# Gated cross-attention with a mixture of experts: the shared MLP one chunk later, and token stage and experts in one block

## The chip, the cores and the metric

The kernel runs on one core of a Trainium2 chip. The metric is device time in microseconds (us) for one launch, the median of the runs; lower is better. A profile of one execution gives the start and duration of the instructions on TensorE (PE; PEld is its weight load), VectorE (DVE), ScalarE (ACT), GpSimd (POOL) and of the transfers that SyncE (SP) issues.

## The reference

The input x has 32 batches of 100 tokens with 256 values. The first half adds gated cross-attention to it; the change does not touch that half. The second half normalises each token, routes it to 2 of 16 experts, and adds a shared MLP and the weighted outputs of the two experts:

```python
x = x + tanh(g_xattn[0]) * xattn(layernorm(x), ctx_1024, ctx_1024, ...)
h = layernorm(x)                                  # 3200 tokens x 256
probs = softmax(h @ router_w + router_b)          # 16 experts
vals, idx = top_k(probs, 2); vals = vals / (sum(vals) + 1e-9)
pos = cumsum of the one-hot choices, minus 1      # the token's place in its expert's rows
mlp(t) = (silu(t @ wg) * (t @ wu)) @ wd           # hidden size 352
routed = sum over 2 of vals * mlp_e(h) where pos < 500, else 0
x = x + tanh(g_ffn[0]) * (h + mlp_shared(h) + routed)
```

An expert takes at most 500 rows, so `pos` depends on all earlier tokens.

## The kernel before

The kernel is a row of blocks, each with a program for every engine: setup, attention, the token stage (`tokens`) and the experts (`experts`). Each engine runs its own program in order, and waits on semaphores. A block begins when the one before has ended on all engines.

The token stage cuts the 32 batches into 8 chunks of 4 (`NC = 8`, 400 tokens). For a chunk c the parts are, by their names in the code:

- ACT `gelu(c)`; DVE `statistics(c)` (adds the attention output to x, then mean and variance); POOL `rstd(c)`; DVE `normalise(c)` (writes h) and `base(c)`; ACT `keep(c)` (copies h into the rows that will be scattered).
- PE `transposes(c)` of h into a PSUM bank pair; ACT `take(c)` copies them to `hT`; PE `logits(c)`.
- Routing: DVE `below_max(c)`, ACT exp, DVE `choose(c)` (the two best experts, ends with `chosen`), PE `positions(c)` (counts earlier tokens of the same expert; it waits for `chosen`), DVE `place(c)` (the row numbers and weights, ends with `routed`), POOL `scatter(c)` (8 indirect transfers that write the chunk's rows to the experts' rows in HBM).
- Shared MLP, in three slices f of the hidden size: PE `gate_up(c, f)`, ACT `silu(c, f)`, DVE `hidden(c, f)`; then PE `down(c, 0)` and `down(c, 1)`, DVE `add(c, 0)` and `add(c, 1)`. There is one `down` bank, so a `down` waits for the `add` before it.

Step c of an engine's loop works on normalisation of chunk c (`lead`) and on routing and shared MLP of chunk c-1 (`trail`). Steps 0 and 1, and 6 to 8, are written out; steps 2 to 5 are a hardware loop. On PE the order in a step is `gate_up(c-1, 0..2)`, `down(c-2, 1)`, `transposes(c)`, `down(c-1, 0)`, `positions(c-1)`, `logits(c)`. On DVE it is `below_max(c-1)`, `hidden(c-1, 0)`, `statistics(c)`, `hidden(c-1, 1)`, `normalise(c)`, `hidden(c-1, 2)`, `add(c-2, 1)`, `choose(c-1)`, `base(c)`, `add(c-1, 0)`, `place(c-1)`. On ACT: `silu(c-1, 0)`, exp, `silu(c-1, 1)`, `silu(c-1, 2)`, `take(c)`, `gelu(c+1)`, `keep(c)`; each change among silu, exp and gelu has a table load ahead of it. POOL runs `rstd(c)` and then `scatter(c-2)`, and after the last scatter it waits until all have landed.

The experts stage loops over 16 experts: SP loads an expert's 500 rows and, later, the weights of the next but one; PE transposes the rows, then `gate_up` and `down`; POOL scatters the results into `out` by indirect transfers that add. The rows of expert 0 are loaded at the start of the block.

Of the kernel before, what the change touches and what calls it, by code (L numbers as in the profile page):

```python
# [4 lines left out]
F32 = mybir.dt.float32  # L5
# [11 lines left out]
KT = 3  # L17
# [1044 lines left out]
def tokens(nc, ins, m, out):  # L1062
# [7 lines left out]
    with ExitStack() as ctx:  # L1070
        def sb(name, shape, dt=F32):
            return ctx.enter_context(nc.sbuf_tensor(name, shape, dt))

        def pair(name, shape, dt=F32):
            return [sb(f"{name}{s}", shape, dt) for s in range(2)]

        def psum(name, shape):
            return ctx.enter_context(nc.psum_tensor(name, shape, F32))

        def sem(name):  # L1080
            return ctx.enter_context(nc.semaphore(name))

        st = sb("h_stats", [LQ, CB, 6])
        carrier = sb("h_carrier", [1, 1])
        mv = pair("h_mean_var", [LQ, CB, 2])
        var = pair("h_var_eps", [LQ, CB])
        rs = pair("h_rstd", [LQ, CB])
        h = pair("h_chunk", [LQ, CB, D])
        hT = pair("h_T", [128, KH, CN])
        ge = pair("gelu", [LQ, CB, D])  # L1090
        h2 = sb("h2", [LQ, B, D + 2])

        lg = sb("logits", [LQ, CB, E])
        top = sb("logit_max", [LQ, CB])
        below = sb("logits_minus_max", [LQ, CB, E])
        ex = sb("logits_exp", [LQ, CB, E])
        total = sb("exp_sum", [LQ, CB])
        pr = sb("router_probs", [LQ, CB, E])
        v8 = sb("best_values", [LQ, CB, 8])
        i8 = sb("best_experts", [LQ, CB, 8], U32)  # L1100
        idx = sb("experts2", [LQ, 2, CB])
        oh = sb("one_hot", [LQ, 2, CB, E])
        chosen = sb("chosen", [LQ, CB, E], BF16)
        extra = sb("chosen_sum", [LQ, E])
        run = pair("chosen_before", [LQ, E])
        run_b = sb("chosen_before_bf", [LQ, E], BF16)
        at = sb("positions_at", [LQ, 2, CB, E])
        pos = sb("position", [LQ, 2, CB])
        within = sb("within", [LQ, 2, CB])
        slot = sb("slot", [LQ, 2, CB])  # L1110
        far = sb("far", [LQ, 2, CB])
        inverse = sb("exp_sum_inv", [LQ, CB])
        den, den_eps, den_inv = (sb(f"weight_sum{n}", [LQ, CB]) for n in ("", "_eps", "_inv"))
        wn = sb("weight_norm", [LQ, 2, CB])

        wg, wu, wd = mlp_weights(nc, ctx, "shared")
        sg = pair("shared_silu", [128, CN])
        hid = pair("shared_hidden", [128, NF, CN])
# [7 lines left out]
        lpart, ppart = tp[0][0:LQ, CN:CN + CB * E], pp[0:LQ, 0:CB * E]  # L1126

        w_loaded = sem("shared_loaded")
        gelu_done, x1_done = sem("gelu_done"), sem("x1_done")
        bn_done, stats_done, rstd_step = sem("h_bn_done"), sem("h_stats_done"), sem("h_rstd_step")  # L1130
        h_done, base_done, h_kept = sem("h_done"), sem("base_done"), sem("h_kept")
        t_done, t_emptied, logits_done = sem("h_t_done"), sem("h_t_emptied"), sem("logits_done")
        r, below_done, exp_done = sem("route_step"), sem("below_max_done"), sem("router_exp_done")
        chosen_done, counted, routed = sem("chosen_done"), sem("counted"), sem("routed")
        scattered = sem("scattered")
        gu_done, silu_done, hid_done = sem("gate_up_done"), sem("silu_done"), sem("hidden_done")
        down_done, added = sem("down_done"), sem("shared_added")

        def batches(t, c):
            return t[:, bass.ds(c * CB, CB), 0:D]  # L1140

        def batch(t, c, j):
            return t[:, bass.ds(c * CB + j, 1), 0:D].rearrange("p o d -> p (o d)")

        def over_chunks(eng, step):
# [9 lines left out]
        def after_first(c, n=1):  # L1155
            return not (isinstance(c, int) and c < n)

        with nc.Block() as block:

            @block.sync  # L1160
            def _(sp):
                load_mlp(sp, (wg, wu, wd), ins["sw_gate"], ins["sw_up"], ins["sw_down"], w_loaded)
                for e in range(2):
                    load_expert(sp, ins, m, e, e)
                sp.wait_ge(w_loaded, 16 * MLP_LOADS)
                for c in range(NC):

                    sp.wait_ge(added, 2 * c + 2)
                    sp.dma_start(out[c * CB:(c + 1) * CB, :, :].rearrange("b t d -> t b d"),
                                 m.x[:, c * CB:(c + 1) * CB, :]).then_inc(m.base_stored, 16)  # L1170

            @block.vector
            def _(dve):
                def statistics(c, s):

                    dve.wait_ge(gelu_done, c + 1)
                    nc.vector.scalar_tensor_tensor(batches(m.x, c), ge[s][:, :, :], m.tanh[0:LQ, 0:1],
                                                   batches(m.x, c), ALU.mult, ALU.add).then_inc(x1_done, 1)
                    dve.wait_ge(x1_done, c + 1)
                    nc.vector.memset(carrier[:, :], 0.0)  # L1180
                    for j in range(CB):
                        last = nc.vector.bn_stats(st[:, j, :], batch(m.x, c, j))
                    last.then_inc(bn_done, 1)
                    dve.wait_ge(bn_done, c + 1)
                    nc.vector.memset(carrier[:, :], 0.0)
                    for j in range(CB):
                        last = nc.vector.bn_aggr(mv[s][:, j, :], st[:, j, :])
                    last.then_inc(stats_done, 1)

                def normalise(c, s):  # L1190
                    dve.wait_ge(rstd_step, 2 * c + 2)
                    if after_first(c, 2):

                        dve.wait_ge(t_done, c - 1)
                        dve.wait_ge(h_kept, c - 1)
                    for j in range(CB):
                        last = nc.vector.tensor_scalar(h[s][:, j, :], batch(m.x, c, j), mv[s][:, j, 0:1],
                                                       rs[s][:, j:j + 1], ALU.subtract, ALU.mult)
                    last.then_inc(h_done, 1)

                def base(c, s):
                    dve.wait_ge(h_done, c + 1)
                    nc.vector.scalar_tensor_tensor(batches(m.x, c), h[s][:, :, :], m.tanh[0:LQ, 1:2],
                                                   batches(m.x, c), ALU.mult, ALU.add).then_inc(base_done, 1)

                def wide(t):
                    return t.unsqueeze(2).to_broadcast([LQ, CB, E])

                STEPS = 18

                def then(c, i, ins_, carry=False):

                    ins_.then_inc(r, 1)
                    dve.wait_ge(r, STEPS * c + i)
                    if carry:
                        nc.vector.memset(carrier[:, :], 0.0)

                def below_max(c):
                    dve.wait_ge(logits_done, c + 1)
                    then(c, 1, nc.vector.tensor_tensor(lg[:, :, :], lpart.rearrange("p (j e) -> p j e", e=E),  # L1220
                                                       m.br[:, :].unsqueeze(1).to_broadcast([LQ, CB, E]), ALU.add))
                    then(c, 2, nc.vector.reduce_max(top[:, :], lg[:, :, :], axis=X))
                    nc.vector.tensor_tensor(below[:, :, :], lg[:, :, :], wide(top[:, :]), ALU.subtract
                                            ).then_inc(below_done, 1)
# [581 lines left out]
```

## Time and the profile before

| what | us |
|---|---|
| median of 3 runs (lowest, highest) | 1175.68 (1174.93, 1179.72) |
| the profiled execution's own time | 1170.57 |
| its span, first to last instruction | 1168.8 |
| token stage, first instruction to the first transpose of expert 0 | 709.84 to 880.79 |
| experts, from there to the end | 880.79 to 1168.8 |

In the rows further down a time is microseconds from the span's start. A line such as L1403 is a line of the kernel printed above. "x4" says how many instructions a row merges; a duration of a merged row reaches from the first start to the last end. The bracket at the end of a row is idle time of the engine just ahead of it, and what ended it.

### The profile page before, as it was taken

Reading aid. Unit: us, or ns where it says so; the run is one execution under the profiler, and the core shown is the slowest. Engines: PE = TensorE matmul, PEld = TensorE weight load, DVE = VectorE, ACT = ScalarE, POOL = GpSimd, SP = SyncE. Lnnn points to the kernel's source line nnn. Section 1 sums busy time; section 2 is a strip of 40 time slices with the busy share of each in tenths; the row PEclk is TensorE's granted clock in tenths of the full one; section 3 lists DMA queues with packets and bytes.
Section 4 is the critical chain, followed back from the end, with each engine's and each line's share of the span. In section 5 each row is a group of like instructions: output and inputs, shape, how many; then the busy total and the mean of one; then the engine's idle time right before and its main releaser. Section 6 shows DMA issues by size and latency. Waiting matters only on the chain. (4 is left out here: it accounts for less than half of the span.)

```text
span 1168.8 us, 21730 instructions
## 1 busy us (share of the span) xinstructions
PE 1035.9 (89%) x7608; PEld 701.1 (60%) x7608; DVE 673.8 (58%) x1985; ACT 603.3 (52%) x1128; POOL 718.5 (61%) x967
## 2 busy tenths in 40 slices
PE   1799999999999999999999864999938999999994
PEld 0567677667767766767777643656624556555562
DVE  3677777878787777878787732888821222212221
ACT  0677676777777676777777533667501111111110
POOL 3558687777868677777868641355640564555455
PEclk8899999999999999999999995999987999999998
DMA  6211111111111111211111003122111444455432
GB/s 181 56 51 44 23 55 38 41 36 51 45 33 45 39 46 31 55 40 34 45 48 30 13 1 114 32 61 63 50 50 46 109 111 112 97 127 124 103 84 20
DMA packets 73182, 69.71 MB, mean 60 GB/s; under 512 B 29416, under 2 KB 64128, under 8 KB 73082
## 3 DMA queue, kind: packets, MB, share of 16 engines
q1 hardware_dynamic: 40928, 59.73, 17.4%
q0 software_dynamic: 30720, 7.92, 4.8%
q8 instruction: 59, 0.97, 0.3%
q10 hardware_dynamic: 1434, 0.75, 0.3%
q14 instruction: 41, 0.34, 0.1%
HBM read 43.02 MB, written 26.33 MB: 59 GB/s over the span
## 5 line engine op out<-in xcount | busy, mean ns | idle before, releaser
L573 DVE TENSOR_REDUCE score_max<-max_ring 100x1 f32<-100x361 f32 x512 | 267.3, 529 | 129.6 <-PE max_ring L870 123.4
L716 ACT ACTIVATE probs<-scores 120x800 f32<-120x800 f32 (+1 forms) x192 | 160.7, 837 | 57.5 <-PE scores L894 53.4
L421 POOL TENSOR_TENSOR q_block_lo<-minus_max_T,half_rows_bf 64x400 bf16<-64x400 bf16 x128 | 108.8, 850 | 121.4 <-ACT minus_max_T L743 114.0
L870 PE MATMUL max_ring<-k_hi_and_lo,q_block_hi 128*100 128x361 bf16 x512 | 164.3, 326 | 5.8 <-DVE score_max L573 5.7
L1686 ACT ACTIVATE expert_silu<-expert_gate_psum 128x500 f32<-128x500 f32 (+1 forms) x48 | 28.1, 586 | 221.4 <-PE expert_up_psum L1641 221.4
L1603 POOL DMA_INDIRECT out<-y,output_row x64 | 126.8, 1981 | 25.4 <-issue 25.4
L1717 DVE TENSOR_TENSOR expert_hidden<-expert_silu,expert_up_psum 128x500 f32<-128x500 f32 (+1 forms) x48 | 32.4, 674 | 186.4 <-ACT expert_silu L1686 186.4
L890 PE MATMUL scores<-q_block_hi,k_hi_and_lo 128*120 128x400 bf16 (+1 forms) x384 | 132.5, 345 | 0.0
L894 PE MATMUL scores<-q_block_lo,k_hi_and_ones 128*120 128x400 bf16 (+1 forms) x384 | 127.6, 332 | 0.0
L402 POOL TENSOR_TENSOR q_block_hi<-q_hi_twice,pairmask_bf 128x800 bf16<-128x800 bf16 x64 | 96.0, 1521 | 35.2 <-ACT q_hi_twice L701 35.2
L1581 POOL TENSOR_TENSOR expert_carrier<-eps 1x1 f32<-1x1 f32 x94 | 34.8, 469 | 126.7 <-DVE y L1707 68.3
L926 PE MATMUL sum_bank<-probs,v 120*32 120x100 f32 (+1 forms) x3072 | 105.7, 255 | 6.6 <-ACT probs L716 6.5
L926 PEld LDWEIGHTS sum_bank<-probs,v 120*32 120x32 f32 (+1 forms) x3072 | 63.2, 109 | 62.0 <-ACT probs L716 32.7
L850 PE MATMUL ring<-wv,cT 128*120 128x256 f32 (+1 forms) x384 | 98.0, 379 | 0.0
L1641 PE MATMUL expert_gate_psum<-rows_T,expert_gate 128*128 128x500 f32 (+1 forms) x192 | 91.1, 597 | 7.1 <-DMA expert_down<-in_w_down 5.0
L412 POOL TENSOR_TENSOR q_block_lo<-q_lo,headmask_bf 128x800 bf16<-128x800 bf16 x64 | 96.0, 1522 | 0.0
L870 PEld LDWEIGHTS max_ring<-k_hi_and_lo,q_block_hi 128*100 128x100 bf16 x512 | 63.2, 124 | 44.5 <-issue 20.0
L1641 PE MATMUL expert_up_psum<-rows_T,expert_up 128*128 128x500 f32 (+1 forms) x192 | 89.5, 589 | 0.0
L835 PE MATMUL ring<-knT,wk 128*128 128x361 f32 x256 | 88.8, 469 | 0.0
L1653 PE MATMUL expert_down_psum<-expert_down,expert_hidden 128*125 128x256 f32 (+1 forms) x384 | 85.8, 379 | 1.4 <-DVE expert_hidden L1717 1.4
L1653 PEld LDWEIGHTS expert_down_psum<-expert_down,expert_hidden 128*125 128x125 f32 (+1 forms) x384 | 71.8, 187 | 19.4 <-issue 6.9
L850 PEld LDWEIGHTS ring<-wv,cT 128*120 128x120 f32 (+1 forms) x384 | 67.5, 183 | 12.2 <-issue 0.2
(196 smaller groups left out, 1996.5 us busy)
## 6 DMA issues: line engine op xcount, KB each, us to landing
ctx_raw<-in_ctx SPq DMA_DIRECT2D x32, 360.0 KB
expert_rows_weighted<-zeros SPq DMA_DIRECT2D x16, 503.9 KB
rows<-expert_rows_weighted SPq DMA_DIRECT2D x16, 503.9 KB
k_hi_and_ones<-k_hi_and_lo SPq DMA_DIRECT2D x64, 90.2 KB, 2.3
expert_gate<-in_w_gate SPq DMA_DIRECT2D x16, 352.0 KB
expert_up<-in_w_up SPq DMA_DIRECT2D x16, 352.0 KB
expert_down<-in_w_down SPq DMA_DIRECT2D x16, 256.0 KB
x<-in_x SPq DMA_DIRECT2D x8, 400.0 KB
```

The costliest lines, as they stand in the source:

```text
L402: last = nc.gpsimd.tensor_tensor(qbh[b % 3][:, k, :, :].rearrange("p (c h) q -> p c h q", c=2), qd[:, k, :, :].unsqueeze(2).to_broadcast([ ...
L421: nc.gpsimd.tensor_tensor(qbl[b % 3][other, k, 4 * c:4 * c + 4, :], mT[other, :].unsqueeze(1).to_broadcast([64, 4, LQ]), m.half_b[other, : ...
L573: nc.vector.reduce_max(mx[b % 2][:, h ^ 4:(h ^ 4) + 1], mring[h % 2][0:LQ, 0:LK], axis=X).then_inc(max_emptied[h % 2], 1)
L716: nc.scalar.activation(probs[u % 2][0:KN[u % KT], :, :].rearrange("p (c h) q -> p c (h q)", c=2), scores[0:KN[u % KT], :, 0:4 * LQ], ACT.E ...
L850: last = nc.tensor.matmul(bank_of(name, b)[0:KN[t], at:at + D], cT[:, k, KOFF[t]:KOFF[t] + KN[t]], m.wv[:, k, :], start=k == 0, stop=k == ...
L870: nc.tensor.matmul(bank, qbh[b % 3][:, k, j, :], keys, start=not clips, stop=True).then_inc(max_filled[h % 2], 1)
L890: nc.tensor.matmul(banks[c], ks[w][:, 2 * k + c, keys], qbh[w][:, k, 4 * c:4 * c + 4, :], start=True, stop=clips)
L894: return nc.tensor.matmul(banks[c], k1[w][rows, 2 * k + c, keys], qbl[w][rows, k, 4 * c:4 * c + 4, :], start=False, stop=True, skip_group_ ...
L926: last = nc.tensor.matmul(ob[32 * g:32 * g + 32, group * LQ:(group + 1) * LQ], v[b % 3][0:KN[t], t, 4 * group + g, :], probs[u % 2][0:KN[t ...
L1603: nc.gpsimd.indirect_dma_start(out=out_rows, out_offset=bass.IndirectOffsetOnAxis(ap=at_f[s][:, t:t + 1], axis=0), in_=y[s][:, t, :], in_o ...
L1641: last = nc.tensor.matmul(bank[0:FN[f], 0:CAP], wt[:, k, 128 * f:128 * f + FN[f]], xT[s][:, k, :], start=k == 0, stop=k == KH - 1)
L1653: last = nc.tensor.matmul(dn[i][0:RN, j, :], hid[s][0:FN[f], f, t * RN:(t + 1) * RN], w[s][2][0:FN[f], f, :], start=f == 0, stop=f == NF - 1)
```

## The change

Token stage and experts become one block: `tokens` and `experts` return their programs, and each engine runs the one and then the other. The block's end between them goes, with POOL's wait for its scatters; SP waits for the scatters instead, just ahead of loading the rows of expert 0. The two stages share four pairs of PSUM banks (the counts of `positions` go to the second `down` bank) and the hidden tiles. Expert 0's first `down` waits for the last shared `add`. The base of the last two chunks is stored after the row loads of experts 0 and 1.

The shared MLP works on chunk c-2 while routing works on chunk c-1, with three `hT` tiles in place of two. The loop over chunks has ten steps, all written out. The order in a step changes on PE (`positions(c-1)` now stands between the second and the third `gate_up`), on DVE (`choose(c-1)` moves ahead of `normalise(c)`, `place(c-1)` ahead of `base(c)`), and ACT keeps its order. The memory of the attention's weights and context is given back before the token stage.

```diff
-        hT = pair("h_T", [128, KH, CN])
+    hT = [sb(f"h_T{s}", [128, KH, CN]) for s in range(3)]
...
-        gp = [psum(f"gate_psum{s}", [128, 512]) for s in range(2)]
-        up = [psum(f"up_psum{s}", [128, 512]) for s in range(2)]
-        dn = psum("down_psum", [128, 2, D])
-        tp = [psum(f"hT_psum{k}", [128, 512]) for k in range(KH)]
-        pp = psum("positions_psum", [128, 512])
+    gp, up, tp, dn = m.gate_bank, m.up_bank, m.row_bank, m.down_bank[0]
+    pp = m.down_bank[1].rearrange("p j d -> p (j d)")
...
-            for c in range(2):
-                step(c, c % 2, True, c > 0)
-            with eng.Fori(1, NC // 2 - 1) as it:
-                for s in range(2):
-                    step(it * 2 + s, s, True, True)
-            for c in range(NC - 2, NC + 1):
-                step(c, c % 2, c < NC, True)
+        for c in range(NC + 2):
+            step(c, 0 <= c < NC, 0 <= c - 1 < NC, 0 <= c - 2 < NC)
...
# DVE
+        def step(c, lead, route, mlp):
+            s = c % 2
+            if route:
+                below_max(c - 1)
+            if mlp:
+                hidden(c - 2, s, 0)
+            if lead:
+                statistics(c, s)
+            if mlp:
+                hidden(c - 2, s, 1)
+            if route:
+                choose(c - 1)
+            if lead:
+                normalise(c, s)
+            if mlp:
+                hidden(c - 2, s, 2)
+                if c > 2:
+                    add(c - 3, 1)
+            if route:
+                place(c - 1, 1 - s)
+            if lead:
+                base(c, s)
+            if mlp:
+                add(c - 2, 0)
...
# PE
-                    if trail:
-                        for f in range(NF):
-                            gate_up(c - 1, t, f)
-                            if not lead and f == 2:
-                                positions(c - 1)
-                        if after_first(c, 2):
-                            down(c - 2, s, 1)
-                    if lead:
-                        transposes(c, s)
-                    if trail:
-                        down(c - 1, t, 0)
-                        if lead:
-                            positions(c - 1)
-                    if lead:
-                        logits(c, s)
+            if mlp:
+                gate_up(c - 2, s, 0)
+                gate_up(c - 2, s, 1)
+            if route:
+                positions(c - 1)
+            if mlp:
+                gate_up(c - 2, s, 2)
+                if c > 2:
+                    down(c - 3, 1 - s, 1)
+            if lead:
+                transposes(c, s)
+            if mlp:
+                down(c - 2, s, 0)
+            if lead:
+                logits(c, s)
...
# POOL, end of the token stage
-                pool.wait_ge(scattered, 16 * 2 * B)
...
# ACT
+            if mlp:
+                silu(c - 2, s, 0)
+            if route:
+                act.wait_ge(below_done, c)
+                nc.scalar.activation(ex[:, :, :], below[:, :, :], ACT.Exp).then_inc(exp_done, 1)
+            if mlp:
+                silu(c - 2, s, 1)
+                silu(c - 2, s, 2)
+            if lead:
+                take(c, s)
+            if c + 1 < NC:
+                gelu(c + 1, 1 - s)
+            if lead:
+                keep(c, s)
...
+def store_base(sp, m, out, c):
+    sp.wait_ge(m.shared_added, 2 * c + 2)
+    sp.dma_start(out[c * CB:(c + 1) * CB, :, :].rearrange("b t d -> t b d"),
+                 m.x[:, c * CB:(c + 1) * CB, :]).then_inc(m.base_stored, 16)
...
# experts, SP
+            if isinstance(e, int) and e == 0:
+                sp.wait_ge(m.rows_scattered, 16 * 2 * B)
+            if isinstance(e, int) and e == 2:
+                for c in range(NC - 2, NC):
+                    store_base(sp, m, out, c)
...
# experts, PE down
-                        if not (isinstance(e, int) and e == 0):
-                            pe.wait_ge(y_done[i], e)
+                if isinstance(e, int) and e == 0:
+                    pe.wait_ge(m.shared_added, 2 * NC)
+                else:
+                    pe.wait_ge(y_done[i], e)
...
+        of_tokens, of_experts = tokens(nc, ctx, ins, m, out), experts(nc, ctx, ins, m, out)
+        with nc.Block() as block:
...
+            @block.tensor
+            def _(pe):
+                of_tokens[3](pe)
+                of_experts[3](pe)
```

## Rows read from the trace of the kernel before

**Rows 1.** Windows: busy us of each engine (x instructions), mean PE clock; token stage, experts.

```profile
709.84:880.79 170.95, 134.40 (x617) 87.30 (x617) 112.90 (x490) 84.72 (x118) 78.12 (x80) 0.90 0.23 66
880.79:1168.80 288.01, 264.55 (x896) 155.51 (x896) 54.51 (x80) 44.03 (x80) 143.72 (x190) 0.97 0.39 93
```

**Rows 2.** Timeline of PE, step 7 of the token stage: start, duration, instruction.

```profile
825.19 1.59 PE L1403 MATMUL gate_psum<-h_T,shared_gate 128*128 128x400 f32 x4
...
830.64 1.51 PE L1403 MATMUL gate_psum<-h_T,shared_gate 128*96 128x400 f32 x4
...
833.33 2.76 PE L1415 MATMUL down_psum<-shared_down,shared_hidden 128*100 128x256 f32 x12
...
837.02 2.81 PE L1415 MATMUL down_psum<-shared_down,shared_hidden 128*100 128x256 f32 x12 [0.25 <-DVE x L1292]
839.81 0.23 PE L1386 MATMUL positions_psum<-chosen,earlier_bf 100*100 100x64 bf16 x1
...
840.07 1.56 PE L1378 MATMUL hT_psum<-router_w,h_T 128*100 128x16 f32 x16
841.48 1.59 PE L1403 MATMUL gate_psum<-h_T,shared_gate 128*128 128x400 f32 x4
```

**Rows 3.** Timeline of ACT, the first two silu of the same step.

```profile
828.16 0.50 ACT L1453 ACTIVATE shared_silu<-gate_psum 128x400 f32<-128x400 f32 x1 [0.80 <-PE up_psum L1403]
...
831.54 0.50 ACT L1453 ACTIVATE shared_silu<-gate_psum 128x400 f32<-128x400 f32 x1
```

**Rows 4.** Timeline of DVE, from the first instruction of `place(5)` to the first of `choose(6)`.

```profile
825.16 0.25 DVE L1250 TENSOR_REDUCE chosen_sum<-chosen 100x16 f32<-100x64 bf16 x1
...
828.17 0.22 DVE L1220 TENSOR_TENSOR logits<-hT_psum,router_b 100x64 f32<-100x64 f32 x1
...
829.30 1.28 DVE L1177 SCALAR_TENSOR_TENSOR x<-gelu,tanh_gates,x 100x1024 f32<-100x1024 f32 x1
...
832.36 0.54 DVE L1286 TENSOR_TENSOR shared_hidden<-shared_silu,up_psum 128x400 f32<-128x400 f32 x1
833.88 1.43 DVE L1197 TENSOR_SCALAR h_chunk<-x,h_mean_var,h_rstd 100x256 f32<-100x256 f32 x4 [0.99 <-POOL h_rstd L1337]
...
836.79 0.21 DVE L1229 TENSOR_REDUCE exp_sum<-logits_exp 100x4 f32<-100x64 f32 x1
```

**Rows 5.** Timeline of PE, from chunk 0's transposes to the second slice of its MLP.

```profile
718.34 1.56 PE L1369 MATMUL hT_psum<-ident,h_chunk 100*128 100x100 f32 x8 [10.89 <-DVE h_chunk L1197]
720.89 2.85 PE L1378 MATMUL hT_psum<-router_w,h_T 128*100 128x16 f32 x16 [0.99 <-ACT h_T L1458]
723.58 3.01 PE L1403 MATMUL gate_psum<-h_T,shared_gate 128*128 128x400 f32 x4
...
729.00 1.51 PE L1403 MATMUL gate_psum<-h_T,shared_gate 128*128 128x400 f32 x4
```

**Rows 6.** POOL's last scatter (timeline), eight scatters' landing (transfers), expert 0's rows (chain).

```profile
864.95 0.99 POOL L1345 DMA_INDIRECT expert_rows_weighted<-o_projection,scatter_at  x1 [0.30 <-issue]
...
expert_rows_weighted<-o_projection,scatter_at POOLq DMA_INDIRECT x8, 2.4
...
873.07 7.67 DMA rows<-expert_rows_weighted
```

**Rows 7.** Timeline of PE, the beginning of expert 0.

```profile
880.79 1.93 PE L1627 MATMUL rowsT_psum<-ident,rows 125*128 125x125 f32 x8 [19.12 <-DMA rows<-expert_rows_weighted]
883.49 3.67 PE L1641 MATMUL expert_gate_psum<-rows_T,expert_gate 128*128 128x500 f32 x4 [0.77 <-ACT rows_T L1678]
...
889.83 1.84 PE L1641 MATMUL expert_gate_psum<-rows_T,expert_gate 128*128 128x500 f32 x4
```

**Rows 8.** Windows as in rows 1, over the three longest idle stretches of PE.

```profile
13.75:30.65 16.90, 0.00 (x1) 0.00 (x1) 5.99 (x20) 2.07 (x4) 7.85 (x17) 0.65 0.50 160
699.28:704.40 5.12, 0.01 (x1) 0.00 (x0) 1.29 (x5) 0.60 (x1) 2.54 (x6) 0.73 0.01 3
861.67:880.79 19.12, 0.00 (x1) 0.00 (x1) 0.75 (x1) 0.00 (x0) 3.35 (x4) 0.60 0.22 67
```

More of the change, by code:

```diff
@@ new lines, in tokens @@
+    idx = sb("experts2", [LQ, 2, CB])
+    oh = sb("one_hot", [LQ, 2, CB, E])
+    chosen = sb("chosen", [LQ, CB, E], BF16)
+    extra = sb("chosen_sum", [LQ, E])
+    run = pair("chosen_before", [LQ, E])
+    run_b = sb("chosen_before_bf", [LQ, E], BF16)
+    at = sb("positions_at", [LQ, 2, CB, E])
+    pos = sb("position", [LQ, 2, CB])
+    within = sb("within", [LQ, 2, CB])
+    slot = sb("slot", [LQ, 2, CB])
+    far = sb("far", [LQ, 2, CB])
+    inverse = sb("exp_sum_inv", [LQ, CB])
+    den, den_eps, den_inv = (sb(f"weight_sum{n}", [LQ, CB]) for n in ("", "_eps", "_inv"))
@@ new lines, in on_scalar, with gelu, silu, take @@
+    def on_scalar(act):
+        def gelu(c, s):
+            if after_first(c, 2):
+                act.wait_ge(x1_done, c - 1)
+            nc.scalar.activation(ge[s][:, :, :], batches(m.proj, c), ACT.Gelu).then_inc(gelu_done, 1)
+        def silu(c, s, f):
+            n = NF * c + f
+            q = (f + s) % 2
+            act.wait_ge(gu_done, n + 1)
+            if not (isinstance(c, int) and n < 2):
+                act.wait_ge(hid_done, n - 1)
+            nc.scalar.activation(sg[q][0:FN[f], :], gp[q][0:FN[f], 0:CN], ACT.Silu).then_inc(silu_done, 1)
+        def take(c, s):
+            act.wait_ge(t_done, c + 1)
+            for k in range(KH):
+                nc.scalar.activation(hT[c % 3][:, k, :], tp[k][:, 0:CN], ACT.Copy).then_inc(t_emptied, 1)
+        def keep(c, s):
+            act.wait_ge(h_done, c + 1)
+            for dst in (h2, m.proj):
+                nc.scalar.activation(batches(dst, c), h[s][:, :, :], ACT.Copy)
+                last = nc.scalar.activation(dst[:, bass.ds(c * CB, CB), D], m.token[0:LQ, bass.ds(c * CB, CB)],
+                                            ACT.Copy)
+            last.then_inc(h_kept, 1)
+        def step(c, lead, route, mlp):
+            s = c % 2
+            if mlp:
[12 more added lines that the diff above has]
+                keep(c, s)
+        gelu(0, 0)
+        over_chunks(step)
@@ new lines, in sb, with pair, sem @@
+    def sb(name, shape, dt=F32):
+        return ctx.enter_context(nc.sbuf_tensor(name, shape, dt))
+    def pair(name, shape, dt=F32):
+        return [sb(f"{name}{s}", shape, dt) for s in range(2)]
+    def sem(name):
+        return ctx.enter_context(nc.semaphore(name))
+    w, loaded = m.expert_w, m.expert_loaded
+    rows = pair("rows", [RN, RT, D + 2])
+    at_f = pair("output_row", [RN, RT], U32)
+    weight = pair("row_weight", [RN, RT])
+    out_rows = out.rearrange("b t d -> (b t) d")
@@ new lines, in experts @@
+    xT = pair("rows_T", [128, KH, CAP])
+    sg = pair("expert_silu", [128, CAP])
+    hid = m.hidden
+    y = pair("y", [RN, RT, D])
+    carrier = sb("expert_carrier", [1, 7])
+    gp, up, tp, dn = m.gate_bank, m.up_bank, m.row_bank, m.down_bank
+    rows_loaded = [sem(f"rows_loaded{s}") for s in range(2)]
+    numbered = sem("output_row_done")
+    scattered = [sem(f"y_scattered{s}") for s in range(2)]
+    t_done, t_emptied = sem("rows_t_done"), sem("rows_t_emptied")
+    gu_done, silu_done, hid_done = sem("expert_gate_up_done"), sem("expert_silu_done"), sem("expert_hidden_done")
@@ new lines, in on_scalar, with take, silu, step @@
+    def on_scalar(act):
+        def take(e, s):
+            for k in range(KH):
+                act.wait_ge(t_done, 2 * e + k + 1)
+                if not new(e):
+                    act.wait_ge(gu_done, NF * e - NF)
+                nc.scalar.activation(xT[s][:, k, :], tp[k][:, 0:CAP], ACT.Copy).then_inc(t_emptied, 1)
+        def silu(e, s, f):
+            n = NF * e + f
+            q = (f + s) % 2
+            act.wait_ge(gu_done, n + 1)
+            if not (isinstance(e, int) and n < 2):
+                act.wait_ge(hid_done, n - 1)
+            nc.scalar.activation(sg[q][0:FN[f], :], gp[q][0:FN[f], 0:CAP], ACT.Silu).then_inc(silu_done, 1)
+        def step(e, s, use):
+            silu(e, s, 0)
+            silu(e, s, 1)
+            if not (isinstance(e, int) and e == E - 1):
+                take(e + 1, 1 - s)
+            silu(e, s, 2)
+        take(0, 0)
+        over_experts(act, step)
@@ L1731, in build @@
+    return on_sync, on_vector, on_gpsimd, on_tensor, on_scalar
 def build(nc, ins, out):
@@ L1739, in build @@
         m.proj = sb("o_projection", [LQ, B, D + 2])
-        m.wq, m.wk, m.wv, m.wo = (sb(n, [128, KH, D]) for n in ("wq", "wk", "wv", "wo"))
         m.gb_pre = sb("gain_offset_pre", [128, 2, KH])
```

908 lines of the change are left out of this document (394 added, 514 removed).

## The prediction, made before the result was known

> **What bounds the kernel now.** I first cut the span into stages with the windows view [rows 1]. The change touches the token stage (170.95 us) and the start of the experts (288.01 us); attention ahead of them stays. In the token stage PE is busy for 134.40 us at a mean clock of 0.90, DVE for 112.90. Where the other 36 us of PE go is read from the timelines. In a step of the pipeline PE has next to no idle time [rows 2]: from one chunk's first `gate_up` to the next it takes 841.48 - 825.19 = 16.29 us, and the only bracket is 0.25. So the stage's middle is bound by PE's own work. The idle time lies at the two ends. At the front PE waits 10.89 us for the first h and then works cold: a gate slice takes 3.01 us at 723.58 and 1.51 at 729.00 [rows 5], which are the 1.2 and the 2.4 GHz level. At the back PE stands for 19.12 us until expert 0's rows arrive [rows 7]: POOL issues its last scatter at 864.95, a scatter lands in about 2.4 us, the rows are only issued at 873.07, and take 7.67 [rows 6]. The experts are again PE's, 264.55 of 288.01 us busy [rows 1], so a shift of their start is a shift of the end.
>
> **The change part by part.** Two things can gain: the block's end (865 + 2.4 = 867.4 to 873.07, so 5.7 us), and the shared MLP of the last chunk, which can now fill PE while the last rows are scattered and loaded. Two things can lose: the pipeline is one chunk deeper, and PE's order is new.
>
> *The order on PE.* `positions(c-1)` moves from the end of the step, where its input was nearly always ready, to a place between `gate_up` 1 and 2. It waits for `chosen`, the end of `choose(c-1)`. On DVE, `choose(c-1)` stands behind `below_max(c-1)`, `hidden(c-2, 0)`, `statistics(c)` and `hidden(c-2, 1)`; and `below_max(c-1)` needs `logits(c-1)`, the last work of PE's step before. So every step is a loop through both engines, and `gate_up` 2, both `down`, the transposes and the logits are queued behind the waiting `positions`. I work out its length from the start of `gate_up` 0:
>
> - silu 0 starts at 828.16 - 825.19 = 2.97 [rows 2, 3] and takes 0.50: 3.5. `below_max` (828.17 to 829.30, less 0.5 for `hidden` 0: 0.6 us [rows 4]) is done by then.
> - `hidden` 0 takes 0.5: 4.0. `statistics` takes 832.36 - 829.30 = 3.06 [rows 4]: 7.05. silu 1 starts 831.54 - 828.16 = 3.38 behind silu 0 [rows 3], so it ends at 6.85 and is just in time. `hidden` 1, 0.5: 7.55.
> - `choose` with the handoff to PE: 839.81 - 836.79 = 3.0 [rows 2, 4]: `positions` starts at 10.55.
> - PE: `positions` 840.07 - 839.81 = 0.26, `gate_up` 2 833.33 - 830.64 = 2.69, then `down`, transposes and the wait for `add` 837.02 - 833.33 = 3.69, the other `down` 2.79, `logits` 1.41 [rows 2]: 10.84 together.
>
> The step is 10.55 + 10.84 = 21.4 us against 16.29. PE's idle gap in it runs from 830.64 - 825.19 + 0.16 = 5.6 (two slices, and the 0.16 by which a row's end overlaps the next start [rows 2]) to 10.55: 4.9 us. Nothing shortens it much: were `statistics` free, silu 1 would still end at 6.85, and `choose` at 10.35 at the earliest. And if ACT had nothing to do between its two silu, `gate_up` 1 would still end at 5.6, with silu, `hidden` and `choose` (0.5 + 0.5 + 3.0) behind it, so the gap is never under 4 us.
>
> *The deeper pipeline.* Step 1 has no MLP now. From 723.58, the end of `logits(0)`: `below_max` 0.6, `statistics` 3.06, `choose` 3.0, `normalise` 1.43 [rows 4], cold transposes 1.56, wait for `take` 0.99, cold logits 723.58 - 720.89 = 2.69 [rows 5]: 13.4. The first `gate_up` starts at 737.0, where it was 723.58.
>
> *The steps.* Steps 2 to 7 are six of 21.4: 128.4, so step 8 begins at 865.4. Step 2 lacks one `down` (2.8) but has a cold first slice (one took 729.00 - 723.58 = 5.4 [rows 5], where a warm one takes 2.69), which cancel.
>
> *The end.* In step 8 `statistics` is gone: `hidden` 1 ends at 6.85 + 0.5, `choose` at 10.35, `positions` and `gate_up` 2 at 13.3, `down(5, 1)` and its `add` at 17.0, `place(7)` 828.17 - 825.16 = 3.0 [rows 4] at 20.0, which is 885.4. Eight scatters at 0.99 + 0.30 are 10.3 us; from the last one's start, 9.0 after the first, 2.4 us to landing [rows 6]: 896.9. Rows, 7.67: 904.5. PE meanwhile has 38 us of work in steps 8 and 9 (17.0 to the `add`, 2.8, 8.1 for three slices, then three `down` of 2.8 with two waits of 0.9), to 903.5. So the hiding works: PE waits for about 1 us, and the 19.12 us of idle time and the 5.7 of the block's end are gone. But the MLP of one more chunk now lies in their place, and from step 8 to expert 0 it is 904.5 - 865.4 = 39.1 us as it was 880.79 - 841.48 = 39.3. Expert 0 starts at 904.5 where it started at 880.79: +23.7. It starts warm: the first gate and up took 889.83 - 883.49 = 6.34 cold and would take 2 x 1.84 = 3.7 warm [rows 7], and the transposes gain a little: -3. Net +21.
>
> *The clock.* A gap of 4.9 us in every step can drop PE to the half clock. Three long idle stretches show how long PE stood before the grant fell: (0.65 - 0.5) / 0.5 x 16.90 = 5.1 us, 0.46 x 5.12 = 2.4, and 0.2 x 19.12 = 3.8 [rows 8]. Two of three came sooner than 4.9. After a fall the slices ran cold for 729.00 - 723.58 = 5.4 and 6.34 us [rows 5, 7], at half the work, so a fall costs 2.7 to 3.2, about 3, and all of it is on the path, as the work behind `positions` is PE's alone. There are seven gaps (steps 2 to 8): 0 if none falls, 21 if all do. With two of three as the rows have it, I take four: +12.
>
> The Trainium skill speaks against this change here (TensorE: Matmul & The Clock Gate, section "HAM oscillation — how this bites in real kernels"): a loop in which every pass makes TensorE wait long enough meets the low clock again in every pass. The three falls above agree in kind; that it happens in each of seven passes, no run here shows. By that rule the clock's term would be seven falls, +21, and the sum 1217; by the rows it is four, +12, and 1208.
>
> *At nothing* go the shared banks and hidden tiles (PE and DVE run both stages in order, the needed waits are behind them), the bases of the last two chunks (behind the row loads on SP, done long before the first result of an expert is scattered), the written-out loop (step 7, from which I took the rows, was written out before [rows 2]), the waits of POOL (`rstd(c)` stands ahead of `scatter(c-2)`, whose 10.3 us fit into a step of 21.4), and ACT's work behind the transposes: it keeps its distance to the step's end, a `down` and the logits, 2.79 + 1.41 us, and ACT waited 0.80 us for PE ahead of silu 0 [rows 3]. If that cover fails, the step grows by what silu 0 is late.
>
> Sum: step 8 starts 13.4 + 128.4 us after 723.58 and started 841.48 - 723.58 = 117.9 after it, +23.9; the end -0.2; the warm start -3; the clock +12: +33 us, to a span of 1201.8. The profiled execution took 1170.57 us, 1.8 more than its span, and the median of the runs is 5.1 above that. On the median: 1175.68 + 33 = 1208 us.
>
> **The rivals.**
>
> - *Few falls of the clock* (none to two of seven). For it: one of the three stretches held 5.1 us. Time: 1175.7 + 21 to 27 = 1196 to 1203. Chance 0.27.
> - *A fall in each step*: six or seven times 3. For it: the two stretches that fell within 4.9 us. Against it: the third, and the work between the gaps. Time: 1175.7 + 21 + 18 to 21 = 1215 to 1218. Chance 0.18. It is what the rule of the Trainium skill cited above leads to.
> - *PE doesn't wait at `positions`*, so that the change does what a deeper pipeline can: faster. With no gap the front still costs 13.4, and seven gaps of 4.9 (34) come off my sum without the clock: 1175.7 + 21 - 34 = 1162. It decides from a gap below 4.9 - 21/7 = 1.9 us. Against it stands that `chosen` follows `hidden(c-2, 1)`, which follows `gate_up` 1 of the same step. Chance 0.04.
> - *No change within the measurement*: a gap of about 2 us, by a mix of the two. Chance 0.03.
>
> **How the numbers follow.** My forecast, three to five falls, has 0.48 and gives 1175.7 + 21 + 9 to 15 = 1206 to 1212; with 2 us either way for the front, the landing and `choose`, 1203 to 1215. Few falls reach down to 1194 and a fall in each step up to 1222. The range 1192 to 1222 leaves out the two quick cases and the tails, under 2 in 10. Half a per cent, 5.9 us, is what a measurement of this kernel can tell: faster 0.04, same 0.03, slower 0.93.
>
> **What the profile would show.** PE idle for 4 to 5 us ahead of `positions` in steps 2 to 8, ended by DVE's `chosen`; first gates 21 to 25 us apart; the first `gate_up` near 737; row loads of expert 0 issued near 897, no idle of more than 3 us ahead of its transposes, and experts as long as before less 3 us. Half-clock slices behind some of the gaps. I am wrong if the first gates stay 16 to 17 us apart, or if the experts don't shift with their start.

## The result and the profile after

The changed kernel takes 1209.19 us (1207.58 to 1209.8) against 1176.12 us of the kernel before in the same runs: ratio 1.0274, 95% interval 1.0249 to 1.0299, so 33 us slower. The profiled execution took 1208.6 us, with a span of 1206.9.

The windows of the stages come first, as in [rows 1] but cut at the transposes of chunk 0 and of expert 0. The columns are the length, the busy time of PE, PEld, DVE, ACT and POOL (x instructions), the mean PE clock, the DMA share and GB/s.

```profile
723.53:923.59 200.06, 152.87 (x616) 97.22 (x616) 108.68 (x473) 79.89 (x114) 72.93 (x78) 0.83 0.15 42
923.59:1206.90 283.31, 260.46 (x896) 153.83 (x896) 54.81 (x81) 43.91 (x80) 143.62 (x190) 0.98 0.41 97
```

From chunk 0's transposes to expert 0's it is 200.06 us; before it was 880.79 - 718.34 = 162.45 [rows 5, 7]. PE does nearly the same work in it (616 instructions against 617 in the token stage of [rows 1]), at a mean clock of 0.83; in the kernel before, from 718.34 to 880.79, it was 0.92. The experts are 288.01 - 283.31 = 4.7 us shorter.

The timeline of PE in the changed kernel: the front, step 5, and the end.

```profile
726.09 2.85 PE L1355 MATMUL rows_T_psum<-router_w,h_T 128*100 128x16 f32 x16 [0.99 <-ACT h_T L1434]
735.41 0.29 PE L1363 MATMUL down_psum<-chosen,earlier_bf 100*100 100x64 bf16 x1 [6.48 <-DVE chosen L1229]
...
739.29 2.85 PE L1355 MATMUL rows_T_psum<-router_w,h_T 128*100 128x16 f32 x16 [0.99 <-ACT h_T L1434]
741.98 3.01 PE L1380 MATMUL gate_psum<-h_T,shared_gate 128*128 128x400 f32 x4
...
810.98 1.59 PE L1380 MATMUL gate_psum<-h_T,shared_gate 128*128 128x400 f32 x4
...
821.50 0.29 PE L1363 MATMUL down_psum<-chosen,earlier_bf 100*100 100x64 bf16 x1 [4.90 <-DVE chosen L1229]
...
821.95 2.96 PE L1380 MATMUL gate_psum<-h_T,shared_gate 128*96 128x400 f32 x4
824.70 2.55 PE L1380 MATMUL up_psum<-h_T,shared_up 128*96 128x400 f32 x4
827.09 2.76 PE L1392 MATMUL down_psum<-shared_down,hidden 128*100 128x256 f32 x12
...
834.79 1.59 PE L1380 MATMUL gate_psum<-h_T,shared_gate 128*128 128x400 f32 x4
...
920.26 2.84 PE L1392 MATMUL down_psum<-shared_down,hidden 128*100 128x256 f32 x12 [0.84 <-DVE x L1277]
923.59 1.07 PE L1608 MATMUL rows_T_psum<-ident,rows 125*128 125x125 f32 x8 [0.49 <-DMA rows<-expert_rows_weighted]
925.49 1.92 PE L1622 MATMUL gate_psum<-rows_T,expert_gate 128*128 128x500 f32 x4 [0.82 <-ACT rows_T L1660]
```

The reader sees three things that [rows 2] doesn't have. PE stands for 4.90 us ahead of `positions`, until `chosen`. The gate row of the slice behind it takes 2.96 us where a warm one takes 1.51 [rows 2] (warm is the 2.4 GHz level, cold the 1.2 GHz level). And a step is 834.79 - 810.98 = 23.81 us long. At the end, the 19.12 us of idle time in [rows 7] are 0.49 us, and the first gate of expert 0 is warm, 1.92 us. The view of what PE waits for at the first instruction of `positions` has all eight chunks:

```profile
  DVE chosen L1229: 39.6, 8
```

39.6 us in eight waits: 6.48 in step 1 and 33.1 in steps 2 to 8 (4.52 to 4.90 each). The windows of three of these waits, of steps 2, 5 and 8, and of PE's work behind each of them:

```profile
749.03:753.67 4.64, 0.00 (x0) 0.00 (x0) 4.34 (x32) 1.22 (x2) 2.46 (x3) 0.79 0.00 0
753.67:764.43 10.76, 10.25 (x49) 6.75 (x50) 5.61 (x22) 4.96 (x8) 7.04 (x7) 0.77 0.27 77
816.60:821.50 4.90, 0.01 (x1) 0.01 (x1) 4.60 (x32) 1.23 (x2) 2.67 (x4) 0.84 0.04 9
821.50:834.79 13.29, 13.04 (x62) 8.81 (x62) 6.52 (x24) 4.68 (x7) 6.54 (x7) 0.80 0.26 71
888.13:892.65 4.52, 0.00 (x1) 0.00 (x1) 2.94 (x22) 1.23 (x2) 3.24 (x4) 0.89 0.09 23
892.65:905.75 13.10, 12.16 (x40) 7.33 (x41) 4.51 (x19) 0.50 (x1) 0.00 (x1) 0.78 0.12 35
```

PE does no work in the waits, DVE is busy in the first two (4.34 of 4.64, 4.60 of 4.90), and the mean granted clock in them is already below 1.00 (0.79 to 0.89). Behind each of them it is about 0.8. In the other four waits it is 0.73 to 0.86, and 0.80 to 0.83 behind them.

**The account.** The first `gate_up` comes 741.98 - 726.09 = 15.89 us behind `logits(0)`, before 2.69 [rows 5]: +13.2. The six steps from there to step 8 (at 882.51) take 140.53 us, where in the kernel before seven take 117.9 from 723.58 [rows 2, 5]: +22.6. Step 8 to expert 0's transposes takes 41.08 us, before 39.31 [rows 2, 7]: +1.8. The experts: -4.7. Sum +32.9, beside the +33.1 of the medians. The two profiled spans differ by 5.2 us more, which lie ahead of chunk 0's transposes (723.53 against 718.34); the last experiment comes back to that.

### The profile page after: what moved, and what is told of

The parts are those of the page before. It is cut to its first block and busy times, and to the rows that moved or that the text cites. A ratio compares the mean times of both kernels' runs of the same rounds, so it can differ in the third digit from the quotient of the medians.

```text
span 1206.9 us, 21507 instructions
## 1 busy us (share of the span) xinstructions
PE 1055.9 (87%) x7608; PEld 709.6 (59%) x7608; DVE 684.9 (57%) x1985; ACT 602.2 (50%) x1126; POOL 713.2 (59%) x967
## 5 line engine op out<-in xcount | busy, mean ns | idle before, releaser
L1668 ACT ACTIVATE expert_silu<-gate_psum 128x500 f32<-128x500 f32 (+1 forms) x48 | 28.1, 586 | 217.8 <-PE up_psum L1622 217.8
L1698 DVE TENSOR_TENSOR hidden<-expert_silu,up_psum 128x500 f32<-128x500 f32 (+1 forms) x48 | 32.4, 674 | 163.4 <-ACT expert_silu L1668 163.4
L1622 PE MATMUL gate_psum<-rows_T,expert_gate 128*128 128x500 f32 (+1 forms) x192 | 89.2, 587 | 6.8 <-DMA expert_down<-in_w_down 4.4
L1622 PE MATMUL up_psum<-rows_T,expert_up 128*128 128x500 f32 (+1 forms) x192 | 88.3, 582 | 0.0
L1636 PE MATMUL down_psum<-expert_down,hidden 128*125 128x256 f32 (+1 forms) x384 | 85.8, 379 | 1.4 <-DVE hidden L1698 1.4
L1636 PEld LDWEIGHTS down_psum<-expert_down,hidden 128*125 128x125 f32 (+1 forms) x384 | 71.8, 187 | 19.4 <-issue 6.9
```

The lines of the kernel that those rows point to most:

```text
L1622: last = nc.tensor.matmul(bank[0:FN[f], 0:CAP], wt[:, k, 128 * f:128 * f + FN[f]], xT[s][:, k, :], start=k == 0, stop=k == KH - 1)
L1636: last = nc.tensor.matmul(dn[i][0:RN, j, :], hid[s][0:FN[f], f, t * RN:(t + 1) * RN], w[s][2][0:FN[f], f, :], start=f == 0, stop=f == NF - 1)
```

## The experiments

**Theory:** the loss is the wait at `positions` in every step: the time that it lasts, and on top of it PE's clock, which falls to the half level in every one of these waits (a fall, from here on). **Rivals:** the deeper pipeline itself loses; the merged block and its shared banks lose; the cold slices have another cause than the wait. Diffs are condensed, and against the changed kernel unless said otherwise. In all texts T is the time from chunk 0's transposes to expert 0's: 162.45 us before, 200.06 in the changed kernel.

**1. `positions` back behind `down`.**

```diff
             if mlp: gate_up(c - 2, s, 0); gate_up(c - 2, s, 1)
-            if route: positions(c - 1)
...
             if mlp: down(c - 2, s, 0)
+            if route: positions(c - 1)
```

> The changed kernel with one edit: on PE, `positions(c-1)` goes back behind `down(c-2, 0)`, just ahead of `logits(c)`; DVE keeps the changed order. Theory (PE stands at `positions` in every step and falls to the half clock there): the step becomes about 18 us instead of 23.4, as PE then only waits about 1.5 us for h ahead of the transposes, no slice behind the old place runs cold, and the time is 1209 - 32 (six steps) - 2 (the end) = 1175, within 1171 to 1179. Rival (the deeper pipeline, the written-out loop or the shared banks cost the time): it stays above 1195.

1174.68 us, ratio 1.0028 (1.0009 to 1.0047). One move takes back 30 of the 33 us. The timeline of its PE, step 4:

```profile
785.06 1.51 PE L1380 MATMUL gate_psum<-h_T,shared_gate 128*96 128x400 f32 x4
...
791.58 0.91 PE L1346 MATMUL rows_T_psum<-ident,h_chunk 100*128 100x100 f32 x8 [1.07 <-DVE h_chunk L1182]
...
795.46 0.19 PE L1363 MATMUL down_psum<-chosen,earlier_bf 100*100 100x64 bf16 x1
```

`positions` has no bracket and the third slice is warm. What is left in steps 3 to 7 is a wait of 1.1 to 1.6 us ahead of the transposes, as DVE still has `choose` ahead of `normalise`: these steps are 17.5 to 18.0 us long, and T is 162.96.

**2. The wait filled.** Ten matmuls, whose output nobody reads, stand ahead of `positions`. They run while PE would wait, so the time of the wait stays and PE's idleness goes. The added wait for `routed` comes before they write to the bank.

```diff
+            if mlp and route:
+                pe.wait_ge(routed, c - 1)
+                for i in range(10):
+                    nc.tensor.matmul(pp[0:LQ, 256:512], hT[(c - 2) % 3][:, 0, 0:LQ], wd[:, 0, :], ...)
             if route: positions(c - 1)
```

> The changed kernel with ten matmuls of 256 columns, whose result nobody reads, on PE between `gate_up` 1 and `positions` in steps 2 to 8; they take 4.3 us at the full clock and so lie inside the gap of 4.6 to 4.9 us. The wait for `chosen` stays. Theory (the gap costs its own length and, on top, a fall of the clock of about 2.6 us in each of seven steps): the slices behind `positions` take 2.7 us and not 4.7 to 5.4, the step is about 21.0, and the time is 1209 - 18 = 1191, within 1188 to 1195. Rival (the slices behind `positions` are slow for another reason, such as DVE reading PSUM): they stay slow, and the time stays within 1205 to 1212.

1190.66 us, ratio 1.0154 (1.0129 to 1.0179). PE, step 4:

```profile
792.32 4.48 PE L1404 MATMUL down_psum<-shared_down,h_T 128*100 128x256 f32 x20
797.37 0.23 PE L1363 MATMUL down_psum<-chosen,earlier_bf 100*100 100x64 bf16 x1 [0.58 <-DVE chosen L1229]
...
797.63 1.56 PE L1380 MATMUL gate_psum<-h_T,shared_gate 128*96 128x400 f32 x4
```

The first row counts each of the ten twice. `positions` starts as late as ever (10.5 us behind the first gate), but the gate row behind it takes 1.56 us in all seven steps, and the steps are 21.0 to 21.4 us long in place of 22.5 to 23.9. T is 183.89, 16 us under that of the changed kernel (19 under that of its second profile, in 8). So the clock's part is shown, and it is the idleness of PE that brings it.

**3. `choose` ahead of `statistics` on DVE,** PE as in the change.

```diff
+            if route: choose(c - 1)
             if lead: statistics(c, s)
             if mlp: hidden(c - 2, s, 1)
-            if route: choose(c - 1)
```

> The changed kernel with one edit: on DVE, `choose(c-1)` stands ahead of `statistics(c)`, right behind `hidden(c-2, 0)`; PE keeps the changed order. Theory (the gap is what DVE has ahead of `chosen`): `choose` waits for the exp, which ends 5.05 us into the step, and `positions` starts at 7.9 and not at 10.3 to 10.5, so the gap is 2.3 us, too short for a fall of the clock; the step is 18.9 and the end 36.7 us: 1209 - 27 - 4.4 = 1178, within 1174 to 1183, about level with the kernel before, as a break-even gap near 1.9 us had it. If the clock falls in such a gap too, 2.6 us for each fall come on top. Rival (PE waits for something other than DVE's order): above 1200.

1185.79 us, ratio 1.0118 (1.0082 to 1.0154): slower than expected. The timeline of PE at the waits of steps 2 and 3, and the windows of these two waits and of the work behind the second:

```profile
754.39 0.23 PE L1363 MATMUL down_psum<-chosen,earlier_bf 100*100 100x64 bf16 x1 [2.22 <-DVE chosen L1229]
...
754.64 1.56 PE L1380 MATMUL gate_psum<-h_T,shared_gate 128*96 128x400 f32 x4
...
772.76 0.23 PE L1363 MATMUL down_psum<-chosen,earlier_bf 100*100 100x64 bf16 x1 [2.22 <-DVE chosen L1229]
...
773.02 2.80 PE L1380 MATMUL gate_psum<-h_T,shared_gate 128*96 128x400 f32 x4
775.61 2.01 PE L1380 MATMUL up_psum<-h_T,shared_up 128*96 128x400 f32 x4
777.46 2.76 PE L1392 MATMUL down_psum<-shared_down,hidden 128*100 128x256 f32 x12
```

```profile
752.17:754.39 2.22, 0.00 (x1) 0.00 (x1) 2.03 (x20) 1.23 (x2) 0.00 (x0) 1.00 0.00 0
770.54:772.76 2.22, 0.00 (x1) 0.00 (x0) 2.03 (x20) 1.23 (x2) 0.00 (x0) 1.00 0.06 24
772.76:780.05 7.29, 7.29 (x25) 4.20 (x26) 5.28 (x17) 0.50 (x1) 3.37 (x4) 0.77 0.05 14
```

The wait is the 2.2 us that was expected, and the clock is 1.00 all through it. But in step 3 it falls right behind it, when PE works again; in step 2, behind a wait of the same length, it doesn't. It falls in steps 3 to 8, and further behind the wait from step to step: the gate row takes 2.80 us in step 3 and 1.79 in step 7, the up row 2.01 and 2.87. So the steps are 20.2 us long in place of the expected 18.9, and T is 180.94. That a wait of 2.2 us would be too short for a fall was wrong. The front is longer as well, as `choose` now holds up `statistics` and `normalise` in step 1: from chunk 0's transposes to the first gate it takes 21.01 us, in the changed kernel 18.45.

**4. The same with four unread matmuls in the shorter wait,** to see whether the clock is all that was missed. The diff is against 3.

```diff
+                for i in range(4):
+                    nc.tensor.matmul(pp[0:LQ, 256:512], ...)
             if route: positions(c - 1)
```

> The kernel with `choose` ahead of `statistics` (gap 2.2 us), with four matmuls of 256 columns more, whose result nobody reads, between `gate_up` 1 and `positions` in steps 2 to 8 (1.7 us at the full clock, so 0.5 us of the gap is left). Theory (in that kernel the half clock behind the short gap costs 1.75 us in each of steps 3 to 8): the slices behind `positions` take 2.7 us for the pair and not 4.4, the step is 18.6 instead of 20.2, and the time falls by 9 to 11 us against the kernel without the matmuls, whose ratio to the kernel before was 1.012: to a ratio of 1.002 to 1.005. Rival (the step of 20.2 comes from a wait of DVE, ACT or POOL and not from the clock): the ratio stays between 1.009 and 1.015.

1179.97 us, ratio 1.0085 (1.006 to 1.011), between what the two theories gave. In the trace the verdict is plainer. PE, step 4:

```profile
786.12 1.89 PE L1404 MATMUL down_psum<-shared_down,h_T 128*100 128x256 f32 x8
788.51 0.23 PE L1363 MATMUL down_psum<-chosen,earlier_bf 100*100 100x64 bf16 x1 [0.50 <-DVE chosen L1229]
...
788.76 1.56 PE L1380 MATMUL gate_psum<-h_T,shared_gate 128*96 128x400 f32 x4
```

The slices behind all seven waits are warm, steps 3 to 7 are 19.0 us long and T is 171.96, 9 us under the kernel without the four matmuls. The medians, each less that of the kernel before beside it (14.65 and 8.58 us), differ by 6 only. Of the other 3 us, 1.9 stand in the experts, whose code is the same: 284.12 us in this profile, 282.22 in the other. The last 1 us isn't explained.

**5. One block without the depth.** Merged block, shared banks and written-out steps as in the change; the MLP one chunk behind and the orders of PE, DVE and ACT as before.

```diff
-            step(c, 0 <= c < NC, 0 <= c - 1 < NC, 0 <= c - 2 < NC)
+            step(c, c < NC, c > 0)
...
+            if trail: gate_up(c - 1, t, 0..2); down(c - 2, s, 1)
+            if lead: transposes(c, s)
+            if trail: down(c - 1, t, 0); positions(c - 1)
+            if lead: logits(c, s)
```

> One part of the change alone: token stage and experts in one block with the shared banks and the written-out loop, but the shared MLP one chunk behind and every engine's order as in the kernel before. Theory: the block's end goes (rows of expert 0 issued right when the last scatter has landed, -5.7 us), and the four steps that were in the hardware loop take 16.2 us and not 17.0 (-3): 1176 - 9 = 1167, within 1164 to 1171, and PE still stands about 13 us ahead of expert 0 and starts it cold. Rival (sharing banks and tiles costs, or the block's end was hidden): 1174 to 1180.

> The kernel with one block and the shared MLP one chunk behind, once more, beside the deep pipeline with the old order. Theory: a ratio to the kernel before of 0.990 to 0.995 as the first time, and above that of the deep pipeline by 0.002 to 0.005. Rival (depth brings nothing, since PE's wait ahead of expert 0 is only exchanged for one at the front): the two agree within 0.002, or this one is the faster.

> The one block with the MLP one chunk behind, once more, to stand beside the deep kernel without a gap on the same chip: ratio to before 0.990 to 0.994, expert 0's transposes 152 us behind chunk 0's, PE idle 12 us ahead of them.

Three runs, beside other kernels: 1164.14, 1160.96 and 1163.22 us, ratios 0.9925 (0.99 to 0.9951), 0.9914 (0.9895 to 0.9932) and 0.9922 (0.9905 to 0.994). The merged block with its written-out steps is no loss but a gain of 0.8%. PE in the first of them, at the start of expert 0:

```profile
875.37 1.93 PE L1616 MATMUL rows_T_psum<-ident,rows 125*128 125x125 f32 x8 [12.08 <-DMA rows<-expert_rows_weighted]
878.07 3.67 PE L1630 MATMUL gate_psum<-rows_T,expert_gate 128*128 128x500 f32 x4 [0.77 <-ACT rows_T L1668]
```

The idle time ahead of expert 0 is 12.08 us where it was 19.12 [rows 7], and T is 152.4. The other 3 us come from steps 2 to 5: 16.1 to 16.3 us each, where the hardware loop of the kernel before takes 16.9 to 17.0.

**6. The depth with the old orders.** `positions` behind `down`, `choose` behind `hidden(c-2, 2)`, three `hT` tiles; only step 8 keeps the order of the change.

```diff
+                if not lead and route: positions(c - 1)
                 gate_up(c - 2, s, 2)
...
             if mlp: down(c - 2, s, 0)
+            if lead and route: positions(c - 1)
```

> The changed kernel (one block, shared MLP two chunks behind) with the engines' order of the kernel before in steps 1 to 7: on PE `positions(c-1)` stands behind `down(c-2, 0)`, on DVE the order is `statistics`, `hidden` 1, `normalise`, `hidden` 2, `add`, `choose`, `base`, `add`, `place`; step 8 keeps the changed order. Theory (depth costs 13 us at the front and pays it back at the end, all the loss is the order): steps of 16.2 to 16.6 us, no half clock in them, 44 to 46 us less than the changed kernel, so a ratio to the kernel before of 0.987 to 0.991, faster than one block alone by up to 4 us because expert 0 starts warm. Rival (a pipeline this deep loses whatever the order, as DVE's 14.6 us of work in a step leave no slack): steps above 17 us, a ratio above 0.996.

1165.62 us, ratio 0.9951 (0.9935 to 0.9967), between what the two theories gave. The steps are 16.1 to 16.3 us long and warm. But PE in step 8 and at expert 0:

```profile
849.93 0.29 PE L1367 MATMUL down_psum<-chosen,earlier_bf 100*100 100x64 bf16 x1 [4.52 <-DVE chosen L1229]
...
850.38 2.96 PE L1384 MATMUL gate_psum<-h_T,shared_gate 128*96 128x400 f32 x4
...
880.02 1.07 PE L1613 MATMUL rows_T_psum<-ident,rows 125*128 125x125 f32 x8 [0.26 <-DMA rows<-expert_rows_weighted]
```

One wait is left, with its cold slice, and T is 155.26: worse than the one block, which on the same chip took 1160.96 us, as the rival of its second run had it. What the depth saves at the end (expert 0 waits for 0.26 us in place of 12.08), it pays at the front and in this wait.

**7. The depth without any wait.** As 6, with `positions(7)` in step 8 behind all three `gate_up` and `down(5, 1)`; the diff is against 6.

```diff
-                if not lead and route: positions(c - 1)
                 gate_up(c - 2, s, 2)
                 if c > 2: down(c - 3, 1 - s, 1)
+                if not lead and route: positions(c - 1)
```

> The deeper pipeline with the order of before on PE and DVE, and in step 8 PE does all three gate_up and down(5,1) ahead of positions(7), so that no step waits at positions. If the depth was only held back by the gap and the cold slices of step 8 in the last such kernel, expert 0's transposes come 5 to 8 us sooner there: 147 to 150 us behind chunk 0's transposes (155.3 in the kernel with the gap in step 8, 152.4 in the one block with the MLP one chunk behind), PE idle for less than 3 us ahead of them, experts 283 to 285 us, ratio to before 0.984 to 0.990, and below that of the one block by 0.003 to 0.008. Rival: the depth has no gain to give, because its front (13 us) eats what the end saves: ratio 0.990 to 0.995, like the one block.

1156.77 us (1151.55 to 1159.57), ratio 0.9858 (0.9834 to 0.9882): the fastest of all. PE in step 8 and at expert 0:

```profile
846.91 2.76 PE L1396 MATMUL down_psum<-shared_down,hidden 128*100 128x256 f32 x12
849.51 0.19 PE L1367 MATMUL down_psum<-chosen,earlier_bf 100*100 100x64 bf16 x1
...
872.09 1.07 PE L1613 MATMUL rows_T_psum<-ident,rows 125*128 125x125 f32 x8 [0.58 <-DMA rows<-expert_rows_weighted]
873.98 1.92 PE L1627 MATMUL gate_psum<-rows_T,expert_gate 128*128 128x500 f32 x4 [0.82 <-ACT rows_T L1665]
```

No wait at `positions` in steps 2 to 8, T is 148.69, and the experts start warm: 1155.0 - 872.09 = 282.9 us. T is 51 us under that of the changed kernel, with the same depth and the same block. So the depth does pay, 0.6% beyond the one block on the same chip, once none of these steps waits at `positions`.

**8. The changed kernel and the kernel before, once more.**

> The changed kernel once more, beside the others. Theory: a ratio to the kernel before of 1.025 to 1.030; every step from 2 to 8 has a gap of 4.5 to 4.9 us ahead of `positions` and half-clock slices behind it again, so that a fall in each step is the rule for this gap and not an accident of one execution; attention's batches take 20.3 or 20.5 us each, by the execution. Rival (the seven falls were chance): some of the seven gaps leave the slices behind them at 2.7 us.

> The kernel before, profiled once more. If the start of chunk 0's transposes in the first profile (718.34) was an early one and the attention of either kernel varies by some 5 us from one execution to the next, it comes between 720 and 726 here, as in the other kernels; if the merged block itself delays attention, it is at 718 to 719 again. The token stage from there to expert 0's transposes: 162 to 163 us, experts 287 to 291.

The changed kernel: 1207.7 us, ratio 1.0289 (1.0266 to 1.0312), T 202.96, again seven waits of 4.5 to 4.9 us with a cold gate row of 2.96 us behind each. Its experts took 285.07 us where the first profile had 283.31, so some 2 of the 4.7 us by which they were shorter can be the execution. The kernel before took 1171.83 us in one run; PE at the two ends of its T of 162.29:

```profile
720.19 1.57 PE L1369 MATMUL hT_psum<-ident,h_chunk 100*128 100x100 f32 x8 [10.56 <-DVE h_chunk L1197]
...
882.48 1.93 PE L1627 MATMUL rowsT_psum<-ident,rows 125*128 125x125 f32 x8 [19.37 <-DMA rows<-expert_rows_weighted]
```

Chunk 0's transposes start at 718.34 and 720.19 in two profiles of the kernel before, and at 720.52 to 726.92 in the eleven of the merged kernels. The three profiles of experiment 5's kernel alone are 4.0 us apart (722.96 to 726.92), so part of the 5.2 us can be the execution. On average the merged kernels start 4.9 us later (724.2 against 719.3); whether the merged block delays setup and attention, two profiles on one side can't tell: it stays open.

## Why the prediction was right, and where it was not

- **The order on PE** held. `positions` was to start 10.55 us behind the first gate and started 10.52 behind it in step 5, the gap was to be 4.9 and was 4.52 to 4.90, ended by `chosen`. Experiment 1 shows that this order is the cause, experiment 3 that what stands ahead of `choose` on DVE sets the length of the wait.
- **The deeper pipeline**, +13.4 (its terms add up to 13.3): measured +13.2.
- **The steps** were to take 128.4 us without the clock. They took 140.53, of which the clock's share (next point, the waits of steps 2 to 7) is 15.2: 125.3. That is 3 us less. Without their falls steps 5 to 7 took 21.1 to 21.2 us and steps 3 and 4 took 20.9, against 21.4. In step 2 (22.45 with its fall of 2.4, so 20.0) the two did not cancel: the cold first slice put `positions` off by 1.2 us (11.69 behind the first gate), and the missing `down` took 2.3 off the work behind it.
- **The clock** is where the forecast missed: three to five falls were forecast, and the term took four. It fell in all seven waits, as in the rival "a fall in each step", and again in all seven of the second run. The price was smaller, though. In step 5, 827.09 - 821.95 = 5.14 us for the third slice against 2.69 [rows 2], and 821.95 - 821.50 = 0.45 for `positions` against 0.26: 2.6 us. Worked out likewise, the seven cost 2.2 to 2.9 us, 18.1 in all, where 4 x 3 = 12 was forecast. Three idle stretches from other stages were too few to tell how often. The rule of the Trainium skill that the prediction weighed (TensorE: Matmul & The Clock Gate, section "HAM oscillation — how this bites in real kernels") had the count right, 14 of 14 waits in two profiles; the sum that it gave, 1217, took 3 us a fall.
- **The end** was to change by -0.2. Step 8 to expert 0 took 41.08 us, of which 2.9 is the clock: 38.2, against 39.1. The hiding worked as described: 0.49 us idle, rows issued 2.4 us behind POOL's last scatter. The trace of the transfers and of POOL:

```profile
914.80 1.00 POOL L1324 DMA_INDIRECT expert_rows_weighted<-o_projection,scatter_at  x1 [0.31 <-issue]
```

```profile
917.21 0.67 SPq L1549 DMA_DIRECT2D rows<-expert_rows_weighted  x2
```

- **The warm start**, -3: the experts were 4.7 us shorter in the first profile of the changed kernel, and 2.9 in the second.
- **The sum.** The clock cost 6 us more than its term; front, steps, end and warm start together came out 5.9 lower than theirs. The two misses cancel, so 1208 beside 1209.19 owes something to luck.
- **At nothing** went the shared banks and the written-out loop. Experiment 5 bears out that they cost nothing: where the orders are kept, the merged block and the written-out steps gain 10 us of T. The prediction had the 19.12 us of idle time and the block's end of 5.7 us among the gains, and they came; it is the waits that outweighed them.
- **The rivals.** That PE doesn't wait at `positions` was given 1162, a ratio of 0.988. Experiment 7 makes that case, with the old orders, and has 0.9858; with one wait left, experiment 6, it is 0.9951. The rival's turning point, a gap of 1.9 us, left out the clock and what a shorter gap costs elsewhere: with 2.2 us, experiment 3, the kernel was 1.2% slower, and with the clock kept up, experiment 4, still 0.85%.

## What to carry to other kernels

When a stage is moved in an engine's order, take the chain of its input from the engine that makes it, within one step, and read how long the consumer will stand; here five small matmuls, placed 5 us too early, held up the 10.8 us of PE's work behind them. On PE, count a wait twice: the time that it lasts, and the cold slices behind it, here 4.9 and 2.6 us. The deeper pipeline paid here only when its last step, too, had ready work between the producer and the consumer.

## What the runs showed of the hardware

The granted clock can fall behind a wait and not in it: in experiment 3 it was 1.00 through all of 2.22 us, and the work behind it ran at a mean of 0.77, while in the step before the same wait had no cold slice behind it. Such a fall cost 777.46 - 773.02 = 4.44 us in place of 2.69, 1.75 us, less than the 2.6 behind waits of 4.9. The waits of 1.1 to 1.6 us in steps 3 to 7 of experiment 1 had no cold slice behind them, nor had one of 2.67 us ahead of the transposes in step 2 of experiment 3. So the length of a wait alone didn't tell whether the clock fell: 2.22 us had a fall in most steps, 2.67 had none. Unread matmuls in the wait kept the clock up and gave 16 us of T back in experiment 2, and 9 in experiment 4.
